# Attention by batch pair and head pair: 32-row strips for cosines and dots, V as weights of the value product

**Profile.** How to read it: one execution, slowest core, us unless ns; L and a number is a source line. 1 busy time by engine, 2 the same in 40 slices (tenths; PEclk the granted TensorE clock), 3 DMA queues, 4 the chain that set the end, 5 groups by cost and what they waited for, 6 DMA issues and landing times.

```text
span 224.0 us, 2871 instructions
## 1 busy us (share of the span) xinstructions
PE 181.5 (81%) x899; PEld 129.2 (58%) x899; DVE 113.2 (51%) x397; ACT 70.4 (31%) x175; POOL 89.7 (40%) x204
## 2 busy tenths in 40 slices
PE   0697699994989999999999995685455696999990
PEld 0474664561335556655746684465333695999980
DVE  2699978877453322232332857488977400122120
ACT  2124447842456312121221124414342303222220
POOL 4657092399400000010345428466552510255452
PEclk9999799999599855555855555555555578899999
DMA  5539999990000000000000000000011148000000
GB/s 103 134 84 294 333 326 338 337 289 3 0 6 0 0 0 0 3 0 0 1 0 0 0 3 0 0 25 23 25 60 53 46 119 149 4 20 16 14 21 11
DMA packets 18933, 15.88 MB, mean 71 GB/s; under 512 B 5405, under 2 KB 14150, under 8 KB 18916
## 3 DMA queue, kind: packets, MB, share of 16 engines
q1 hardware_dynamic: 17444, 14.30, 22.7%
q0 software_dynamic: 896, 1.35, 1.9%
q10 hardware_dynamic: 576, 0.04, 0.2%
HBM read 12.49 MB, written 3.56 MB: 72 GB/s over the span
## 4 chain that ended last, share of the span: by engine, by line
PE 60%; DVE 16%; POOL 8%; DMA 5%; issue 5%; ACT 3%; SPq 1%; DVEq 0%; POOLq 0%; ACTq 0%
PE bank L1105 11%; PE bank L1089 10%; PE bank L1020 8%; PE bank L1220 7%; PE bank L1232 6%; PE bank L1091 3%; DMA G<-slot_tokens 2%; POOL rstd L350 2%; DMA xs<-in_x 2%; PE bank L930 2%; PE bank L1000 2%; PE bank L1119 2%; PE bank L936 2%; PE bank L1147 1%; DVE bns L624 1%
## 5 line engine op out<-in xcount | busy, mean ns | idle before, releaser
L1105 PEld LDWEIGHTS bank<-va,G 128*128 128x128 f32 x128 | 24.1, 281 | 5.5 <-issue 5.1
L768 DVE SCALAR_TENSOR_TENSOR G<-G,bank 128x512 f32<-128x512 f32 x16 | 11.0, 688 | 29.4 <-PE bank L1091 29.4
L1089 PE MATMUL bank<-md,kT 128*128 128x512 f32 x32 | 25.7, 900 | 0.0
L1105 PE MATMUL bank<-va,G 128*128 128x17 f32 x128 | 25.6, 338 | 0.1
L438 POOL DMA_INDIRECT out<-md,G x16 | 14.6, 914 | 25.3 <-DVE md L919 22.4
L919 DVE SCALAR_TENSOR_TENSOR md<-bank,G 80x128 f32<-80x128 f32 x16 | 5.6, 347 | 35.3 <-PE bank L1232 31.4
L582 ACT ACTIVATE G<-G 128x512 f32<-128x512 f32 x16 | 10.1, 629 | 39.2 <-DVE G L768 39.2
L1020 PE MATMUL bank<-md,kh 128*128 128x512 f32 x32 | 20.2, 716 | 0.0
L1220 PE MATMUL bank<-G,w1s 128*128 128x96 f32 x128 | 17.5, 284 | 0.0
L1123 PE MATMUL bank<-ident,md 128*128 128x128 f32 x32 | 10.4, 436 | 8.2 <-ACT md L545 3.6
L1232 PE MATMUL bank<-w2s,G 128*80 128x128 f32 x128 | 17.0, 279 | 0.0
(11 more groups left out here) (221 smaller groups left out, 353.6 us busy)
## 6 DMA issues: line engine op xcount, KB each, us to landing
w1s<-in_L_ffn_w SPq DMA_DIRECT2D x4, 1024.0 KB, 12.0
slot_tokens<-blank SPq DMA_DIRECT2D x1, 1290.0 KB, 12.7
G<-slot_tokens SPq DMA_DIRECT2D x4, 162.5 KB, 3.8
G<-slot_tokens SPq DMA_DIRECT2D x2, 320.0 KB, 6.0
xs<-in_x SPq DMA_DIRECT2D x2, 256.0 KB, 3.9
G<-in_L_attn_W SPq DMA_DIRECT2D x2, 256.0 KB
cx<-in_ctx SPq DMA_DIRECT2D x1, 512.0 KB, 4.0
mk<-in_mask_BxSxS_fk SPq DMA_DIRECT2D x1, 512.0 KB, 5.3
```

Of the source, the lines that this page charges most:

```text
L768: v.scalar_tensor_tensor(group(k), group(k), 0.05, ps[k % 2][:], ALU.mult, ALU.add).then_inc(s["arg_sb"], 1)
L1089: t.matmul(ps[k % 2][:], kT[:, b, :], dotm[h][:, bb, HG * gi:HG * gi + HG, :].rearrange("p n s -> p (n s)"), start=True, stop=False)
L1105: last = t.matmul(ps[2 + b % 2][:, n * 32:n * 32 + HD + 1], G[:, b, n, :], va[:, b, n, :], start=True, stop=True)
```

**Timings so far.**

| | us |
|---|---|
| timed runs, median of 3 (lowest to highest) | 204.97 (204.62 to 206.09) |
| profiled execution, span | 224.0 |
| first cosine product starts (chain of waits) | 31.1 |
| first dot product starts | 65.2 |
| last value product ends | 131.2 |
| first scatter of the last pair's tokens starts | 178.1 |
| TensorE busy in the span | 181.5 (81%) |
| VectorE / ScalarE / GpSimd busy | 113.2 / 70.4 / 89.7 |

**Task.**

```python
Q = einsum('bsh,nhd->bnsd', x, Wq) + bq      # K, V alike; 8 heads, HD = 16
qq = einsum('bnsd,ndq->bnsq', Q, Wc2q) + bc2q  # kq from K; NQ = 8
fid = einsum('bnsq,bntq->bnst', qq, kq) / maximum(|qq| |kq|, 1e-8)
qw = fid * (1 + 0.1 * sin(pi * fid))
cw = einsum('bnsd,bntd->bnst', Q, K) / sqrt(HD)
probs = softmax(0.5 * qw + 0.5 * cw)
attn = concat_heads(einsum('bnst,bntd->bnsd', probs, V)) @ Wo + bo
x1 = layernorm(x + attn)
h = x1 @ W1 + b1                # FFN without a nonlinearity between:
qm = h @ Wm + bm                # W1 Wm and Wqo W2 can be folded
qe = tanh(qm) * cos(qm * pi / 4)
out = layernorm(x1 + (qe @ Wqo + bqo) @ W2 + b2)
```

**Change tried.** Heads lie 16 rows apart, so a pair of heads fills a strip of 32 partitions. A group is now a pair of batches and a pair of heads: 2 products of K = 32 and 256 columns, one per batch, with queries masked only into even and odd heads (`qhm`, `qTm`: 2 copies instead of 8). All four cosine groups of a pair of batches are issued in a row, then its four groups of maxima, each in four PSUM banks. The maxima are transposed into the strips (`mTb`) and subtracted with `negsel` of 32 rows. In the value product V (16 columns and 16 columns of ones) is the weights and the probabilities are streamed; four heads write four column tiles of one bank; the result is copied out, transposed back, divided and projected once per pair of batches. The FFN folding stands before the cosines, in the time of the norms, and 28 + 6 records of keep-warm products are gone. `STAGE_SLOTS` gets a step of four slots per pair.

```diff
-        qh = sb("qh", [128, B, S])
+        mixed = sb("mixed", [128, 8 * S])
-        va = sb("va", [128, B, NH, HD + 1])
+        va = sb("va", [128, B, NH, 2 * HD])
-        STAGE_SLOTS = [[8, 10, 11, 13, 14, 15, 17, 18, 19, 20, 21, 22, 23],
-                       [12, 13, 13, 15, 16, 17, 18, 19, 21, 22, 23, 24, 25],
-                       [14, 15, 16, 19, 20, 21, 22, 23, 24, 25, 27, 28, 29],
-                       [18, 19, 20, 22, 23, 24, 25, 26, 27, 28, 29, 30, 31]]
+        STAGE_SLOTS = [[8, 9, 10, 12, 13, 14, 15, 16, 17, 18, 19, 20, 21],
+                       [12, 13, 14, 16, 17, 18, 19, 20, 21, 22, 23, 24, 25],
+                       [16, 17, 18, 20, 21, 22, 23, 24, 25, 26, 27, 28, 29],
+                       [20, 21, 22, 24, 25, 26, 27, 28, 29, 30, 31, 32, 33]]
...
# VectorE
-            for n in range(NH):
-                v.tensor_scalar(cosm[0][:, :, n, :], qh[:, 0:HALF, :], hm[:, 1, n:n + 1], None,
-                                ALU.mult).then_inc(s["cosm0"], 1)
-            for k in range(GROUPS):
-                dve.wait_ge(s["sin_sb"], k + 1)
-                v.scalar_tensor_tensor(group(k), group(k), 10.0, ps[COS_BANK[k % 4]][:], ...
-                dve.wait_ge(s["max_ps"], k + 1)
-                v.tensor_reduce(mx[:, 2 * pr:2 * pr + 2, 2 * i:2 * i + 2], ...
+            for pr in range(NPAIR):
+                for k in range(HG * pr, HG * pr + HG):
+                    dve.wait_ge(s["sin_sb"], k + 1)
+                    v.scalar_tensor_tensor(group(k), group(k), 10.0, ps[k % 4][:], ALU.add, ALU.mult).then_inc(s["cos_g"], 1)
...
+                for j in range(HG):
+                    dve.wait_ge(s["max_ps"], HG * pr + j + 1)
+                    v.tensor_reduce(mxp[:, batches(pr), 32 * j:32 * j + 2],
+                                    ps[MAX_BANK[j]][:].rearrange("p (b n t) -> p b n t", b=2, n=2), X, ALU.max).then_inc(s["max_sb"], 1)
...
# TensorE
-            keep_warm(5, 14)
-                t.matmul(ps[COS_BANK[k % 4]][:], kh[:, b, :], cosm[h][:, bb, HG * gi:HG * gi + HG, :].rearrange("p n s -> p (n s)"),
-                         start=True, stop=True).then_inc(s["cos_ps"], 1)
-                max_scores(k)
+            def cosine(bank, k, bb):
+                pr, j = divmod(k, HG)
+                b = PAIR * pr + bb
+                return t.matmul(half_bank(bank, bb), kh[strip(j), b, :], qhm[strip(j), :, b, :], start=True, stop=True)
...
-            keep_warm(7, 3)
-            def dots(k):
...
-                t.matmul(ps[k % 2][:], kT[:, b, :], dotm[h][:, bb, HG * gi:HG * gi + HG, :].rearrange("p n s -> p (n s)"),
-                         start=True, stop=False)
-                t.matmul(ps[k % 2][:], negsel[:, bb, :], bd[:, h, HG * gi:HG * gi + HG, :].rearrange("p n s -> p (n s)"),
-                         start=False, stop=True).then_inc(s["dot_ps"], 1)
+            def dots(k0):
...
+                for k in (k0, k0 + 1):
+                    j = k % HG
+                    pair = ps[k % 4][:].rearrange("p (b n s) -> p b n s", b=PAIR, n=2)
+                    for par in range(2):
+                        t.matmul(pair[:, :, par, :], negsel[strip(j), par, :], mTb[strip(j), pb, :],
+                                 start=(par == 0), stop=False, skip_group_check=True)
+                for bb in range(PAIR):
+                    for k in (k0, k0 + 1):
+                        j, b = k % HG, PAIR * (k // HG) + bb
+                        last = t.matmul(half_bank(k % 4, bb), kT[strip(j), b, :], qTm[strip(j), :, b, :],
+                                        start=False, stop=(bb == 1), skip_group_check=True)
+                        if bb:
+                            last.then_inc(s["dot_ps"], 1)
-            def pv(k):
...
-                for i in range(HG):
-                    n = HG * gi + i
-                    last = t.matmul(ps[2 + b % 2][:, n * 32:n * 32 + HD + 1], G[:, b, n, :], va[:, b, n, :], start=True, stop=True)
+            def mix(p, i):
+                pe.wait_ge(s["exp_sb"], HG * p + 2 * i + 2)
+                if i == 0 and p:
+                    pe.wait_ge(s["at_sb"], p)
+                for bb in range(PAIR):
+                    for c in range(4):
+                        n = 4 * i + c
+                        last = t.matmul(ps[U_BANK][strip(c), (2 * bb + i) * 128:(2 * bb + i + 1) * 128], va[:, PAIR * p + bb, n, :],
+                                        head(PAIR * p + bb, n), start=True, stop=True)
...
+            def turn_back(p):
+                pe.wait_ge(s["u_sb"], p + 1)
+                for i in range(4):
+                    last = t.transpose(ps[U_BANK][:, i * 128:(i + 1) * 128], uT[:, i * 128:(i + 1) * 128], ident[:])
+                last.then_inc(s["o_ps"], 1)
...
             for k in range(NSLOTS):
-                if k < GROUPS:
-                    dots(k)
-                if 1 <= k <= GROUPS:
-                    pv(k - 1)
+                if k % 2 == 0 and k + 2 < GROUPS:
+                    dots(k + 2)
+                if k % 4 == 3 and k // 4 < NPAIR:
+                    mix(k // 4, 0)
+                if k % 4 == 0 and 0 <= k // 4 - 1 < NPAIR:
+                    mix(k // 4 - 1, 1)
...
+                if k % 4 == 1 and 0 <= k // 4 - 1 < NPAIR:
+                    turn_back(k // 4 - 1)
+                if k % 4 == 2 and 0 <= k // 4 - 1 < NPAIR:
+                    turn_att(k // 4 - 1)
+                if k % 4 == 3 and 0 <= k // 4 - 1 < NPAIR:
+                    project(k // 4 - 1)
```

More of the change, by code:

```diff
@@ L306, in _ @@
                             pattern=[[-1, 128]], channel_multiplier=1).then_inc(s["c_ident"], 1)
-            for j, wdt in ((0, HD), (1, NQ)):
+            for j, wdt in ((0, HD),):
                 link(g.affine_select(out=hm[:, j, :], in_=hm[:, j, :], compare_op=ALU.is_ge, fill=0.0, base=0,
@@ L325, in rest_of_constants @@
                 link(g.memset(qeT[:], 0.0))
[L326 to L335, removed]
+                g.memset(mxp, 0.0)
+                g.memset(va[:, :, :, HD:2 * HD], 1.0)
+                for j in range(HG):
+                    link(g.affine_select(out=negsel[:], in_=negsel[:], compare_op=ALU.not_equal, fill=-1.0, base=-32 * j,
+                                         pattern=[[-1, 2], [0, 128]], channel_multiplier=1))
                 g.affine_select(out=tri[:], in_=tri[:], compare_op=ALU.is_ge, fill=0.0, base=0,
@@ L389, in _ @@
                                     ALU.mult, ALU.mult).then_inc(s["lowp"], 1)
-            pool.wait_ge(s["hT_sb"], 2 * NHALF)
-            for n in range(NH):
[L393 to L399, removed]
+            for h in range(NHALF):
+                hb = slice(h * HALF, (h + 1) * HALF)
+                for j in range(2):
+                    g.tensor_scalar(qTm[:, j, hb, :], qT[:, hb, :], evod[:, j:j + 1], 1.0,
+                                    ALU.mult, ALU.mult).then_inc(s["qsel"], 1)
             pool.wait_ge(s["l_rows"], 16 * 5)
@@ L480, in _, with unit_queries, turned_maxima @@
                 a.activation(kT[:, hb, :], quads(7), ACT.Identity, bias=bcols[:, 1:2]).then_inc(s["k_sb"], 1)
-            def spread_maxima(h, n):
-                act.wait_ge(s["mT_ps"], h + 1)
[L485 to L494, removed]
+            act.wait_ge(s["fw_ps"], 1)
+            a.activation(fw1T.rearrange("p a b -> p (a b)"), ps[6][:], ACT.Copy).then_inc(s["fw_sb"], 1)
+            act.wait_ge(s["fw_ps"], 2)
+            a.activation(fwqoT[:, 0:NQ, :], ps[7][:, 0:32].rearrange("p (c q) -> p q c", c=4), ACT.Copy).then_inc(s["fw_sb"], 1)
+            a.activation(gwT[:], ps[7][:, 64:64 + NE], ACT.Copy).then_inc(s["fw_sb"], 1)
+            def unit_queries(h):
+                act.wait_ge(s["hT_ps"], 2 * h + 1)
+                act.wait_ge(s["c_half"], 1)
+                for j in range(2):
+                    a.activation(qhm[:, j, h * HALF:(h + 1) * HALF, :], quads(2 * h), ACT.Copy,
+                                 scale=evod[:, j:j + 1]).then_inc(s["qh_sb"], 1)
+            unit_queries(0)
+            act.wait_ge(s["fu_ps"], 1)
+            a.activation(w1m[:], ps[6][:, 0:NQ], ACT.Copy).then_inc(s["fu_sb"], 1)
+            unit_queries(1)
+            def turned_maxima(h):
+                act.wait_ge(s["mT_ps"], h + 1)
+                a.activation(mTb[:, h * HALF:(h + 1) * HALF, :], quads(MAX_BANK[h]), ACT.Copy).then_inc(s["mT_sb"], 1)
             for k in range(GROUPS):
@@ L499, in _ @@
                     act.wait_ge(s["fu_ps"], 2)
[L500 to L517, removed]
+                a.activation(group(k), ps[k % 4][:], ACT.Sin, scale=PI_IN).then_inc(s["sin_sb"], 1)
+                if k == 8:
+                    turned_maxima(0)
             def stage(j, p):
@@ L582, in _ @@
                     a.activation(group(k), group(k), ACT.Exp).then_inc(s["exp_sb"], 1)
-                if k % 2 == 1 and 0 <= (k - 3) // 2 < B:
-                    att_evac(act, a, (k - 3) // 2)
+                if k % 4 == 0 and 0 <= (k - 4) // 4 < NPAIR:
```

(199 more changed lines are left out.)

215 lines of the change are left out of this document (82 added, 133 removed).

**Effect.** Run time went up by 4.6%.

The changed kernel takes 215.23 us (median of 4, 213.19 to 215.55) beside 205.53 us: slower, ratio 1.0458, 95% interval 1.041 to 1.0506. The prediction was 181 us.

The account below looks back on a forecast made before the run. TensorE was taken to bound the kernel where the change acts. From a 224 us span, cosine stage -10, attention loop -22 and later last pair +6 gave 198 us, times 0.915 for timed runs: 181 us, range 169 to 195.

Parts of the forecast that it names:

- The prediction's price of a slot: Attention loop, slots 8 to 16, which also hold earlier pairs' stages: 3.1 us each, from the profiled tail.
- +6 us for the last pair's two slots: End of the kernel: the last pair ends two slots later, adding 6 us to the span.
- The gain in the attention loop, -22 us: Attention loop: overlapping strips and column tiles bring it to 44 us instead of 66.
- a factor of 0.915: Whole kernel: timed runs taken as 0.915 of the profiled span, turning 198 us into 181.
- two side by side, as assumed: Dot products in the attention loop: strips overlap in pairs, 1.1 us a group instead of 2.25.
- 2 us a group: Attention loop: TensorE needs about 2 us a group, with value products and transposes back at 0.43 us each.
- The cosine stage, -10 us: First cosine to first dot product: VectorE left as bound, 24 us instead of 34; folding moves into freed time ahead.
- The way to slower that the prediction named, 213 us: Whole kernel: no strip overlap, loop at 4.3 us a group, half-clock cosines, two slots costing 6 us; slower by over 1%: 0.07.

Follow-up runs that it names:

- the old kernel's second trace: The kernel before, unchanged, traced once more for an execution as short as the timed ones: 205.91 us, span 204.2 us.

**Why the prediction was wrong.**

The forecast was 181 us (169 to 195), faster with a chance of 0.88; measured were 215.2 us beside 205.5, 4.6% slower than before.

**The main cause of the slowdown is the stage table.** It orders FFN, cross attention and router of the four batch pairs by slots, the steps that every engine goes through in order. The table alone, put into the kernel before, made it take 216.6 us instead of 206.5, ratio 1.048, as much as the whole change. It ends the last pair two slots later and begins the first pair's polynomial for the FFN's cosine, on GpSimd, one slot earlier: from that polynomial to the last pair's scatter there are 23 slots instead of 20. This stretch took 71.2 us instead of 62.2, on the mean 3.1 us a slot in both kernels. The reason is read from the traces: stages hand over from engine to engine, and between the first and the last polynomial no engine was busy for more than 29.3 of 43.1 us. The last pair alone two slots later cost the kernel before 7.0 us in that stretch (one execution); which rows of the table cost the rest of the 10 us wasn't separated. The old table, as far as the changed kernel allows it, brought the change back to 210.9 us. The prediction's price of a slot, 3.1 us, was right on the mean, but it took +6 us for the last pair's two slots as the whole cost, and set them against a gain of 22 us that wasn't there. My first account of how the table costs, that a pair's polynomial stands behind stage 5 of the pair ahead, fell: that stage one slot earlier for three pairs left the time at 216.7 us.

**The gain in the attention loop, -22 us, was read from a profile that didn't stand for the timed runs.** This is the step that failed first. The prediction set 44 us for the new loop against 66 for the old. The 66 came from an execution with a span of 224 us that ran its loop at half clock, 4.1 us of TensorE a group; one of 205.9 us ran it mostly at full clock, 2.2 us a group, and took 45 us from first dot product to last value product. The changed loop took 45.4 us, so the 44 were nearly right, in part by luck: 21 us instead of 16 up to slot 8, 24 instead of 28 from there. The gain wasn't there because the old loop took no longer. The 19 us between the span and the timed median were the warning; the prediction scaled them away with a factor of 0.915, as if they lay everywhere.

**The strips did overlap, and the clock took it back.** At half clock four dot products of 256 columns took 1.71 us, as long as one of 512 columns before at that clock: two side by side, as assumed. Eight value products of 128 columns took 1.01 us, where one after the other, at a fourth of those 1.71 us each, they would make 3.4. So TensorE's work was about as forecast, 2 us a group: up to the first polynomial 17.7 us for the dot products and maxima of 14 groups, 4.8 for the value products of 8 and 2.2 for their transposes back. But the changed loop ran there at 0.50, the old one at 1.00: ten slots took 30.2 us after, eleven took 29.1 before. With keep-warm products (TensorE products of the full array whose results nothing uses) before the loop and in every slot, and without the guarded block, the clock was 0.98; they cost 13.8 us of TensorE in that stretch, and the first polynomial came only 1.8 us sooner than without them. The Trainium skill ("TensorE: Matmul & The Clock Gate", Part 1) says that activity releases the throttle; this trace shows no such release, though TensorE was busy 28.7 of 30.2 us there: it stayed at 1.2 GHz throughout. Why the clock stayed low isn't shown. The change brought narrow tiles and dropped the old keep-warm products, and the clock had been at 0.50 to 0.57 since 26 us; and in the profile shown ahead TensorE was busy 53.5 of 54 us at 0.53, with weights of all 128 rows in the dot and value products.

**The cosine stage, -10 us, gave 1.6.** The prediction counted 24 us instead of 34 and put the folding of the FFN's weights, now ahead of the stage, at nothing. The length was right: 24.4 us. But the folded products were not in free time: the copies that went were VectorE's (5.3 us in the chain of the old kernel), and the folding put 5.3 us of TensorE at half clock into the chain instead, so the first cosine started at 35.0 us and not at 31 (32.6 in the old kernel's second trace). Then 4.8 us passed between the last maximum and the first dot product, at a branch around a guarded block that isn't entered. In the old kernel the first keep-warm product behind that branch started 0.3 us after the last score product had started. Without the block on TensorE the gap was 0.05 us and the kernel took 209.8 us. The Trainium skill ("Runtime: NRT & Kernel Launch", Instruction fetch mechanics) says that a branch to a page not yet fetched stalls for it; a jump over more instructions than before fits that, but no run here separates the fetch from the load of the condition and other costs of the branch.

**The way to slower that the prediction named, 213 us, came near the time for partly other reasons:** it had strips that don't overlap, cosines at half clock and two later slots; half clock and later slots were there, but the strips overlapped.

Left over is that the whole change (+9.7 us) and its table alone (+10.0) cost the same: as far as these runs show, the loop's half clock, the branch and the folding together ate the change's savings. They weigh about as much as the table: with the guarded block left out and keep-warm products in the loop, the changed kernel took 200.4 to 205.6 us with its table as it is.

**What to carry to other kernels.**

Where engines step through a common table of stages, count the slots from the first to the last unit of work and multiply by the time of a slot in that stretch; a cheaper main loop doesn't shorten a tail that is made of handoffs. Before a saving is priced, check that the profiled execution is as long as the timed ones, and in which stretch the clock differs. When TensorE's work is packed into narrow tiles, ask what happens to its clock: work halved at half the clock is nothing gained.

**What the runs showed of the hardware that wasn't expected.**

- TensorE 95% busy, mostly with 32-row and 32-column tiles (28.7 of 30.2 us), stayed at a granted clock of 0.50; with 128 x 128 float32 products added before the loop and in each slot it was 0.98 (one trace each).
- A guarded block that isn't entered, with the load of its condition, cost 4.8 us on TensorE where the loop waited behind it, and the time fell by about 5 us without it.
- Float32 products in four column tiles overlapped about 3.3-fold (8 products of 128 columns in 1.01 to 1.05 us at half clock), and 32-row strips issued in twos 2-fold (4 products of 256 columns in 1.71 us).
